# A search for missed counts made one short loop, and its flag read ahead of the evacuations

## The chip, the cores and the metric

One core of one Trainium2 chip runs the whole program. The time is the device time of one execution in microseconds. Five engines take part, each with its own instruction stream: TensorE (PE in the profile; PEld are its weight loads), VectorE (DVE), ScalarE (ACT), GpSimd (POOL) and SyncE (SP), which issues the transfers. A letter q behind a name (DVEq) means what the engine's sequencer does itself: semaphores, branches, register loads, drains.

## The reference

A layer norm, multi-head attention with 16 x 1024 rows of 256 and 8 heads, and a gated feed-forward layer. In the attention only the upper half of each row of scores counts: everything below the 512th largest is masked before the softmax.

```python
scores = jnp.einsum('bhnd,bhmd->bhnm', q, k) / jnp.sqrt(jnp.float32(hd))   # N = 1024, hd = 32
topk_vals = jax.lax.top_k(scores, k_value)[0]                              # k_value = 512
threshold = topk_vals[..., -1:]
scores = jnp.where(scores < threshold, jnp.float32(-1000000000.0), scores)
attn = jax.nn.softmax(scores, axis=-1)
out = jnp.einsum('bhnm,bhmd->bhnd', attn, v)
```

Around it: `x + attention(layernorm(x))`, then `x + ffn(layernorm(x))`.

## The kernel before

Three stages run one after the other: `project` (queries, keys, values and a first guess `shift` of each row's threshold), `attend` (128 groups, one for each head of each batch) and `finish` (output projection and feed-forward). The change is in `attend` alone, on VectorE.

`attend` is a software pipeline. In iteration k, group k+1 is in stage a, group k in stage b, group k-1 in stage c and group k-2 in stage d, written in the code as `do_a` to `do_d`; every engine has one function `iteration`. Eight tiles t of 128 query rows by 1024 keys make a group.

- Stage a: TensorE makes scores into `ps_s[t % 2]` (`scores(t)`, L1233 and L1235), two buffers. VectorE's `evacuate(t)` (L1117) copies them to `Z` and frees the buffer. ScalarE then counts, with the sign of Z minus the guess, how many lie above it (`first`, L946).
- Stage b: two more counts on ScalarE (`second`, `third`, also L946), each after a Newton step of GpSimd on the guess.
- Stage c: from the third count GpSimd makes the miss of each row, `e5`, and the flag's input `miss` (L813 to L819). A row is missed when its count is over 7 off. VectorE reduces `miss` to one number (`reduce_flag`, L1016 to L1020), reads it into a register with four loads (`load_flag`, L1011 and L1012) and branches on it (L1154). If it is zero the search is skipped. Then `exact` tells GpSimd to go on: it computes distances to the guess, Y (`distances(t)`, L806, a ring of four buffers, so tile t needs tile t-4 ranked); VectorE turns their bits (L1123) and takes the 8 nearest (`rank`, L1128); from these comes `near` (L1210) and on GpSimd the exact threshold `thr` (L929).
- Stage d: VectorE's `drop(t)` makes the mask M from Z and `thr` (L1107). TensorE adds scores and mask in `ps_d` (`distance(j)`, three buffers, L1252 to L1257), ScalarE takes the exponent (L969), TensorE multiplies by the values (`products(t)`, fp32, L1268).

VectorE's order in an iteration is written out by hand: `drop` 0 to 3, reduction of the flag, `drop` 4 to 7, `evacuate` 0 and 1, wait for the flag and read it, the search or the jump over it, a drain that reports `exact`, `evacuate` 2 to 5, then turns, ranks and `evacuate` 6 and 7, then `near`. TensorE's is `scores` 0 and 1, `distance` 0 to 2, and then in turn `scores(2+i)`, `distance(3+i)`, `products`. ScalarE's is the eight second counts with exponents 0 to 3 behind counts 4 to 7, the first counts with exponents 4 to 9, the third counts with exponents 10 to 15. The next iteration's `drop` needs `thr` of this one.

The search before has a first step of its own (a narrowing of the bracket `lo`, `hi`, half a Newton step, and `exact_counts`: eight counts of 1024 elements on VectorE, each followed by a drain), a second flag, a second branch over the rest (L1170), and then a loop of up to three searches written out, two by Newton and one by halving. `run` unrolls 30 iterations into one loop body and runs it four times, with the rest ahead and behind it, so each iteration's code holds its own copy of the search.

The branch and what stands behind it:

```python
                    load_flag()
                    with dve.If(dve.snap(bad) > 0):
                        ...
                    dve.drain().then_inc(exact, 1)
```

Of the kernel before, what the change touches and what calls it, by code (L numbers as in the profile page):

```python
# [6 lines left out]
I32 = mybir.dt.int32  # L7
ALU = mybir.AluOpType
# [3 lines left out]
P = 128  # L12
B, N, D = 16, 1024, 256
H, HD = 8, 32
KEEP = N // 2
T = N // P
# [12 lines left out]
SPACING = 0.5 * (2.0 * 3.141592653589793) ** 0.5 / N / 1.1  # L29
REACH = 7  # L30
# [8 lines left out]
MARGIN = 2.0 ** -10  # L39
# [522 lines left out]
def attend(nc, qs, ks, vs, shifts, att):  # L562

    ctx = ExitStack()
    with ctx:
        def sb(name, shape, dt=F32):
            return ctx.enter_context(nc.sbuf_tensor(name, shape, dt))
# [29 lines left out]
        shift = two(sb, "shift", [P, T])  # L597
# [18 lines left out]
        YRING = 4  # L616
# [10 lines left out]
        pick = sb("pick", [P, T], I32)  # L627
        half_c = sb("half_c", [P, T])


# [368 lines left out]
        def _(dve):  # L999
# [4 lines left out]
            def iteration(k, par, z, steady=False):  # L1004
# [4 lines left out]
                def load_flag():  # L1009
                    for q in range(4):  # L1010
                        dve.load(regs[q], bad_int[HD * q:HD * q + 1, 0:1])  # L1011
                    dve.reg_mov(bad, dve.snap(regs[0]) + dve.snap(regs[1]) + dve.snap(regs[2]) + dve.snap(regs[3]))  # L1012
# [6 lines left out]
                    dve.drain()  # L1019
                    return nc.vector.reduce_max(bad_int[:, :], bad_row[:, :], AX_X)  # L1020

                def exact_counts(at_t):
                    for t in range(T):
                        nc.vector.tensor_scalar(Y[t % YRING][:, :], zo[:, t, :], at_t[:, t:t + 1], None, ALU.is_gt,
                                                ALU.add, accum_out=cnt[:, t:t + 1])
                        dve.drain()
                    nc.vector.tensor_scalar(e5[:, :], cnt[:, :], 0.5 - KEEP, None, ALU.add)
                    dve.drain()

                def judge():  # L1030
                    nc.vector.tensor_tensor(miss_sq[:, :], e5[:, :], e5[:, :], ALU.mult)
                    dve.drain()
                    nc.vector.tensor_scalar(miss[:, :], miss_sq[:, :], WINDOW, None, ALU.is_gt)
                    dve.drain()

                def narrow():

                    nc.vector.tensor_scalar(pick[:, :], e5[:, :], float(REACH), None, ALU.is_gt)
                    dve.drain()
                    nc.vector.copy_predicated(lo[:, :], pick[:, :], p[:, :])  # L1040
                    dve.drain()
                    nc.vector.tensor_scalar(pick[:, :], e5[:, :], -float(REACH), None, ALU.is_lt)
                    dve.drain()
                    nc.vector.copy_predicated(hi[:, :], pick[:, :], p[:, :])
                    dve.drain()
                    nc.vector.tensor_tensor(wide[:, :], hi[:, :], lo[:, :], ALU.subtract)
                    dve.drain()

                def settle():

                    nc.vector.tensor_tensor(tnew[:, :], wide[:, :], tol[:, :], ALU.is_le)
# [4 lines left out]
                    nc.vector.copy_predicated(e5[:, :], pick[:, :], half_c[:, :])  # L1056
                    dve.drain()
                    nc.vector.tensor_tensor(tnew[:, :], wide[:, :], tol[:, :], ALU.is_gt)
                    dve.drain()
                    nc.vector.tensor_tensor(miss[:, :], miss[:, :], tnew[:, :], ALU.mult)  # L1060
                    dve.drain()

                def half_newton():

                    nc.vector.tensor_tensor(tnew[:, :], e5[:, :], shift[old][:, :], ALU.mult)
                    dve.drain()
                    nc.vector.tensor_tensor(tnew[:, :], tnew[:, :], miss[:, :], ALU.mult)
                    dve.drain()
                    nc.vector.scalar_tensor_tensor(tnew[:, :], tnew[:, :], 0.5 * SPACING, p[:, :], ALU.mult, ALU.add)
                    dve.drain()  # L1070

                def search(by_newton):
                    if by_newton:

                        half_newton()
                        nc.vector.scalar_tensor_tensor(edge[:, :], wide[:, :], MARGIN, lo[:, :], ALU.mult, ALU.add)
                        dve.drain()
                        nc.vector.tensor_tensor(tnew[:, :], tnew[:, :], edge[:, :], ALU.max)
                        dve.drain()
                        nc.vector.scalar_tensor_tensor(edge[:, :], wide[:, :], 1.0 - MARGIN, lo[:, :], ALU.mult, ALU.add)  # L1080
                        dve.drain()
                        nc.vector.tensor_tensor(tnew[:, :], tnew[:, :], edge[:, :], ALU.min)
                    else:
                        nc.vector.scalar_tensor_tensor(tnew[:, :], wide[:, :], 0.5, lo[:, :], ALU.mult, ALU.add)
                    nc.vector.tensor_copy(pick[:, :], miss[:, :])
                    dve.drain()
                    nc.vector.copy_predicated(p[:, :], pick[:, :], tnew[:, :])
                    dve.drain()

                    nc.vector.tensor_copy(err[:, :], e5[:, :])  # L1090
                    nc.vector.tensor_scalar(pick[:, :], miss[:, :], 0.0, None, ALU.is_equal)
                    dve.drain()
                    exact_counts(p)
                    nc.vector.copy_predicated(e5[:, :], pick[:, :], err[:, :])
                    dve.drain()
                    judge()
                    narrow()
                    settle()
                    reduce_flag()
                    dve.drain()  # L1100
                    load_flag()
# [42 lines left out]
                if do_d:  # L1144
                    for t in range(4, T):
                        drop(t)
                if do_a:
                    for t in range(2):
                        evacuate(t)
                if do_c:  # L1150
                    dve.wait_ge(flag_ready, k)
                    dve.sem_inc(passed_dve, 1)
                    load_flag()
                    with dve.If(dve.snap(bad) > 0):  # L1154

                        dve.drain()
                        nc.vector.tensor_scalar(lo[:, :], shift[old][:, :], 0.25, None, ALU.mult)
                        nc.vector.tensor_scalar(hi[:, :], shift[old][:, :], 1.75, None, ALU.mult)
                        nc.vector.tensor_scalar(tol[:, :], shift[old][:, :], TINY, None, ALU.mult)
                        dve.drain()  # L1160
                        narrow()
                        half_newton()
                        nc.vector.tensor_copy(p[:, :], tnew[:, :])
                        dve.drain()
                        exact_counts(p)
                        judge()
                        reduce_flag()
                        dve.drain()
                        load_flag()
                        with dve.If(dve.snap(bad) > 0):  # L1170

                            narrow()
                            with dve.While(lambda: dve.snap(bad) > 0):
                                search(True)
                                with dve.If(dve.snap(bad) > 0):
                                    search(True)
                                    with dve.If(dve.snap(bad) > 0):
                                        search(False)
                            dve.drain()
                        dve.drain()  # L1180
# [479 lines left out]
```

## Time and profile before

| | |
|---|---|
| three runs | 6445.81, 6458.01 (median), 6458.14 us |
| the profiled execution | 6447.76 us, its span 6446.0 us |
| busy: PE | 4869.0 us (76%) |
| busy: DVE | 4913.0 us (76%) |
| busy: ACT | 5027.7 us (78%) |
| busy: POOL | 3435.0 us (53%) |
| `attend` | from about 620 to 5,780 us |

Times of one instruction count from the start of the span. A line of a group of instructions gives the number, the shortest, median and longest duration in ns, and the first and last start in us. In the timeline each line has start, duration, engine, line, operation, output and inputs, number of instructions merged, and in brackets the idle time of the engine before it with what ended it. Busy shares are means over stages, and an engine that is not the bottleneck may well be idle.

### The profile page before, as it was taken

What the parts mean: (1) busy time and instruction counts of PE and PEld (TensorE: products, weight loads), DVE (VectorE), ACT (ScalarE), POOL (GpSimd) and SP (SyncE); (2) the same over time, 40 slices, a digit from 0 to 9 for tenths busy, and PEclk for the clock granted to TensorE, in tenths of its full rate; (3) what the DMA queues carried; (4) which work ended last, traced back from release to release, by engine and by line L of the source; (5) the groups of instructions that cost most, each with busy time, mean ns of one, the idle gap of its engine ahead of it and who ended that gap; (6) DMA issues with size and microseconds to landing.
All of it is one profiled execution on the core that took longest, in us unless ns stands there. A gap on an engine that the chain in (4) does not pass through costs nothing. (4 is left out here: it accounts for less than half of the span.)

```text
span 6446.0 us, 105175 instructions
## 1 busy us (share of the span) xinstructions
PE 4869.0 (76%) x24652; PEld 2261.9 (35%) x24652; DVE 4913.0 (76%) x8051; ACT 5027.7 (78%) x8882; POOL 3435.0 (53%) x6900
## 2 busy tenths in 40 slices
PE   7876676777777777777777777677777777767888
PEld 4443222333332332323333333233333333325665
DVE  6674877888887888878888888788788788755665
ACT  3434988999998998989999999899999899852333
POOL 2222655666665655656666666566666566542221
PEclk9888888988888888888888889888888898878899
DMA  4342111111111111111111111111111111113332
GB/s 147 141 164 97 49 42 46 48 49 50 51 50 41 49 51 41 50 43 49 50 49 51 50 48 48 47 48 48 48 51 50 42 51 50 41 38 110 113 115 76
DMA packets 398148, 400.03 MB, mean 62 GB/s; under 512 B 206320, under 2 KB 273904, under 8 KB 397296
## 3 DMA queue, kind: packets, MB, share of 16 engines
q1 hardware_dynamic: 397296, 391.50, 19.4%
q14 instruction: 663, 5.43, 0.3%
q8 instruction: 189, 3.10, 0.2%
HBM read 288.36 MB, written 102.24 MB: 61 GB/s over the span
## 5 line engine op out<-in xcount | busy, mean ns | idle before, releaser
L946 ACT ACTIVATE sign_out<-Z,tneg 128x1024 bf16<-128x1024 f32 x3072 | 3510.0, 1144 | 189.4 <-DVE Z L1117 163.5
L1117 DVE TENSOR_SCALAR_CACHE_REDUCE Z<-ps_s,shift_in 128x1024 f32<-128x1024 f32 x1024 | 1299.4, 1280 | 602.7 <-PE ps_s L1235 559.5
L806 POOL TENSOR_SCALAR Y<-Z,y_scale,y_bias 128x1024 f32<-128x1024 f32 x1024 | 1398.7, 1373 | 221.7 <-issue 180.1
L969 ACT ACTIVATE PR<-ps_d 128x512 f32<-128x512 f32 x2048 | 1211.7, 592 | 357.5 <-PE ps_m L1268 202.3
L1252 PE MATMUL ps_d<-qa,ka 128*128 128x512 bf16 x2048 | 873.5, 427 | 759.3 <-DVE M L1107 624.1
L1268 PE MATMUL ps_m<-PR,v_in 128*64 128x512 f32 x4096 | 1160.7, 646 | 347.5 <-ACT PR L969 347.5
L1128 DVE MAX8 cand<-Y 128x8 f32<-128x1024 f32 x1024 | 1234.5, 1215 | 0.0
L1233 PE MATMUL ps_s<-ka,qa 128*128 128x512 bf16 x2048 | 885.3, 432 | 204.8 <-DVE Z L1117 158.6
L1123 DVE TENSOR_SCALAR Y<-Y 128x1024 int32<-128x1024 int32 x1024 | 776.6, 758 | 191.1 <-POOL Y L806 191.1
L1257 PEld LDWEIGHTS ps_d<-identb,M 128*128 128x128 bf16 x8192 | 705.3, 107 | 599.8 <-issue 203.7
L1257 PE MATMUL ps_d<-identb,M 128*128 128x128 bf16 x8192 | 881.5, 236 | 0.0
L1254 PE MATMUL ps_d<-qb,kb 128*128 128x512 bf16 x2048 | 868.9, 424 | 0.0
L1235 PE MATMUL ps_s<-kb,qb 128*128 128x512 bf16 x2048 | 865.4, 423 | 0.0
L1107 DVE TENSOR_SCALAR M<-Z,thr 128x1024 bf16<-128x1024 f32 x1024 | 700.5, 748 | 89.4 <-POOLq L930 80.6
L1252 PEld LDWEIGHTS ps_d<-qa,ka 128*128 128x128 bf16 x2048 | 210.9, 103 | 1414.7 <-issue 517.3
L946 ACT ACTIVATION_READ_ACCUMULATOR sign_out<-Z,tneg 128x1 f32 x3072 | 602.6, 196 | 0.0
L832 POOL TENSOR_SCALAR below<-e 128x8 f32<-128x8 f32 x128 | 30.2, 236 | 900.3 <-DVEq L1181 900.3
L1233 PEld LDWEIGHTS ps_s<-ka,qa 128*128 128x128 bf16 x2048 | 222.9, 109 | 754.2 <-DVE Z L1117 370.9
L1268 PEld LDWEIGHTS ps_m<-PR,v_in 128*64 128x64 f32 x4096 | 208.6, 139 | 561.8 <-ACT PR L969 481.4
L1235 PEld LDWEIGHTS ps_s<-kb,qb 128*128 128x128 bf16 x2048 | 222.2, 108 | 173.2 <-issue 65.1
L1414 POOL TENSOR_TENSOR f_x<-f_x,f_bo 128x256 f32<-128x256 f32 x128 | 120.9, 982 | 267.7 <-DMA f_x<-in_L_attn_x_dram 267.7
L1254 PEld LDWEIGHTS ps_d<-qb,kb 128*128 128x128 bf16 x2048 | 214.7, 105 | 101.3 <-issue 22.4
(173 smaller groups left out, 5377.3 us busy)
## 6 DMA issues: line engine op xcount, KB each, us to landing
qa<-q_parts SPq DMA_DIRECT2D x512, 128.0 KB
ka<-k_parts SPq DMA_DIRECT2D x256, 128.0 KB
ka<-k_parts SPq DMA_DIRECT2D x512, 64.0 KB
qb<-q_parts SPq DMA_DIRECT2D x256, 128.0 KB
kb<-k_parts SPq DMA_DIRECT2D x512, 64.0 KB
q_parts<-p_qp SPq DMA_DIRECT2D x16, 1536.0 KB, 5.2
k_parts<-p_kp SPq DMA_DIRECT2D x16, 1536.0 KB, 5.2
att<-oT SPq DMA_DIRECT2D x256, 66.0 KB
```

The costliest lines, as they stand in the source:

```text
L806: nc.gpsimd.tensor_scalar(Y[t % YRING][:, :], zo[:, t, :], y_scale[:, t:t + 1], y_bias[:, t:t + 1], ALU.mult, ALU.add).then_inc(y_ready, 1)
L946: nc.scalar.activation(sign_out[t % 2][:, :], source[:, t, :], ACT.Sign, bias=at[:, t:t + 1], scale=BELOW, accum_out=acc[r][:, t:t + 1]).t ...
L969: nc.scalar.activation(PR[j % PRING][:, :], ps_d[j % DB][:, :], ACT.Exp, scale=SCALE).then_inc(exp_done, 1)
L1117: nc.vector.tensor_scalar(zn[:, t, :], ps_s[t % 2][:, :], shift_in[old][:, t:t + 1], None, ALU.add, ALU.max, accum_out=top[:, t:t + 1]).th ...
L1123: nc.vector.tensor_scalar(y, y, TURN_BITS, None, ALU.bitwise_xor).then_inc(turned_y, 1)
L1128: nc.vector.max(cand[:, t, :], Y[t % YRING][:, :]).then_inc(ranked, 1)
L1233: nc.tensor.matmul(ps_s[t % 2][:, s], qa[new][:, t * P:(t + 1) * P], ka[new][:, s], start=True, stop=False)
L1235: last = nc.tensor.matmul(ps_s[t % 2][:, s], qb[new][:, t * P:(t + 1) * P], kb[new][:, s], start=False, stop=True)
L1252: nc.tensor.matmul(ps_d[j % DB][:, :], ka2[par][:, t * P:(t + 1) * P], qa2[par][:, s], start=True, stop=False)
L1254: nc.tensor.matmul(ps_d[j % DB][:, :], kb2[par][:, t * P:(t + 1) * P], qb2[par][:, s], start=False, stop=False)
L1257: last = nc.tensor.matmul(ps_d[j % DB][:, i * P:(i + 1) * P], M[:, nh * (T // NB) + i, t * P:(t + 1) * P], identb[:, :], start=False, stop ...
L1268: last = nc.tensor.matmul(ps_m[h * COLS:(h + 1) * COLS, :], v_in[par][:, t, :], PR[(NB * t + h) % PRING][:, :], start=(t == 0), stop=(t == ...
```

## The change

The search becomes one function of one pass, `search`, run in a `While` loop directly inside the branch. It narrows both ends of the bracket, makes a half Newton step, or a halving in every third pass (`turns`), counts, keeps the rows that were not missed, and makes the flag again. The first step of its own, the second branch and the three written-out passes are gone. Of the eight drains between the counts only one is left, ahead of the reuse of the buffers Y, and one behind the last count. On VectorE the wait for the flag, its loads, the branch and the report of `exact` now stand directly behind `drop` 7, ahead of `evacuate` 0 and 1, and `exact` is raised by a plain semaphore increment in place of a drain with an increment.

```diff
-                def exact_counts(at_t):
+                def search():
+                    nc.vector.tensor_scalar(pick[:, :], e5[:, :], float(REACH), None, ALU.is_gt)
+                    nc.vector.tensor_scalar(pick_hi[:, :], e5[:, :], -float(REACH), None, ALU.is_lt)
+                    nc.vector.tensor_tensor(tnew[:, :], e5[:, :], shift[old][:, :], ALU.mult)
+                    nc.vector.tensor_scalar(turns[:, :], turns[:, :], 1.0, None, ALU.add)
+                    dve.drain()
+                    nc.vector.copy_predicated(lo[:, :], pick[:, :], p[:, :])
+                    nc.vector.copy_predicated(hi[:, :], pick_hi[:, :], p[:, :])
+                    nc.vector.scalar_tensor_tensor(tnew[:, :], tnew[:, :], 0.5 * SPACING, p[:, :], ALU.mult, ALU.add)
+                    dve.drain()
...
+                    nc.vector.copy_predicated(p[:, :], pick_hi[:, :], tnew[:, :])
+                    dve.drain()
                     for t in range(T):
-                        nc.vector.tensor_scalar(Y[t % YRING][:, :], zo[:, t, :], at_t[:, t:t + 1], None, ALU.is_gt,
+                        if t == YRING:
+                            dve.drain()
+                        nc.vector.tensor_scalar(Y[t % YRING][:, :], zo[:, t, :], p[:, t:t + 1], None, ALU.is_gt,
                                                 ALU.add, accum_out=cnt[:, t:t + 1])
-                        dve.drain()
...
                     reduce_flag()
                     dve.drain()
                     load_flag()
...
-                if do_a:
-                    for t in range(2):
-                        evacuate(t)
                 if do_c:
                     dve.wait_ge(flag_ready, k)
                     dve.sem_inc(passed_dve, 1)
                     load_flag()
+
                     with dve.If(dve.snap(bad) > 0):
...
+                        nc.vector.tensor_copy(turns[:, :], iota8[:, :, 0])
                         dve.drain()
-                        narrow()
-                        half_newton()
-                        nc.vector.tensor_copy(p[:, :], tnew[:, :])
+                        with dve.While(lambda: dve.snap(bad) > 0):
+                            search()
                         dve.drain()
-                        exact_counts(p)
-                        judge()
-                        reduce_flag()
-                        dve.drain()
-                        load_flag()
-                        with dve.If(dve.snap(bad) > 0):
-
-                            narrow()
-                            with dve.While(lambda: dve.snap(bad) > 0):
-                                search(True)
-                                with dve.If(dve.snap(bad) > 0):
-                                    search(True)
-                                    with dve.If(dve.snap(bad) > 0):
-                                        search(False)
-                            dve.drain()
-                        dve.drain()
-                    dve.drain().then_inc(exact, 1)
+                    dve.sem_inc(exact, 1)
+                if do_a:
+                    for t in range(2):
+                        evacuate(t)
                 if do_a:
                     for t in range(2, 6):
                         evacuate(t)
```

## Rows read from the trace of the kernel before

**Rows 1.** Busy time of PE, PEld, DVE, ACT, POOL in nine groups; clock, DMA share, GB/s.
```profile
2510.20:2858.90 348.70, 272.55 (x1440) 112.14 (x1440) 282.43 (x433) 322.75 (x586) 218.80 (x468) 0.89 0.16 49
```

**Rows 2.** Waits: who waited for whom, us in total, times, longest us.
```profile
POOL below L832 <- DVEq L1181: 900.3, 128, 25.9
...
ACT PR L969 <- PE ps_m L1268: 202.3, 262, 2.3
...
DVE Y L1123 <- POOL Y L806: 191.1, 136, 6.7
...
ACT PR L969 <- PE ps_d L1257: 152.7, 148, 8.3
...
POOL e L813 <- ACT sign_out L946: 89.6, 83, 7.3
```

**Rows 3.** VectorE and its sequencer from flag to `exact`, one group (3030.5 to 3037).
```profile
L1020 DVE TENSOR_REDUCE bad_int<-bad_row x1: 187/187/187, 3030.8 to 3030.8; 128x1 int32<-128x32 f32 x1
...
L1011 DVEq TENSOR_LOAD <-bad_int x4: 309/414/522, 3031.6 to 3033.0; - x4
...
L1154 DVEq COMPARE_BRANCH  x1: 72/72/72, 3033.6 to 3033.6; - x1
...
L1181 DVEq DRAIN  x1: 96/96/96, 3036.7 to 3036.7; - x1
...
L1117 DVE TENSOR_SCALAR_CACHE_REDUCE Z<-ps_s,shift_in x2: 1279/1280/1281, 3033.6 to 3034.8; 128x1024 f32<-128x1024 f32 x2
```

**Rows 4.** Timeline of all engines around the same group, 3010 to 3040.
```profile
3012.32 1.22 DVE L1128 MAX8 cand<-Y 128x8 f32<-128x1024 f32 x1
...
3013.51 3.40 POOL L806 TENSOR_SCALAR Y<-Z,y_scale,y_bias 128x1024 f32<-128x1024 f32 x2 [0.37 <-issue]
...
3020.64 0.74 DVE L1123 TENSOR_SCALAR Y<-Y 128x1024 int32<-128x1024 int32 x1 [1.85 <-POOL Y L806]
...
3026.65 1.13 ACT L946 ACTIVATE sign_out<-Z,tneg 128x1024 bf16<-128x1024 f32 x1
...
3027.03 0.20 POOL L929 TENSOR_TENSOR thr<-near_z,tref 128x8 f32<-128x8 f32 x1
...
3027.58 0.64 POOL L813 TENSOR_SCALAR e<-acc 128x8 f32<-128x8 f32 x1 [0.35 <-issue]
...
3035.24 0.60 ACT L969 ACTIVATE PR<-ps_d 128x512 f32<-128x512 f32 x1 [1.22 <-PE ps_d L1257]
...
3036.27 0.63 PE L1233 MATMUL ps_s<-ka,qa 128*128 128x512 bf16 x1
...
3036.95 0.24 POOL L832 TENSOR_SCALAR below<-e 128x8 f32<-128x8 f32 x1 [5.90 <-DVEq L1181]
...
3038.22 1.28 DVE L1117 TENSOR_SCALAR_CACHE_REDUCE Z<-ps_s,shift_in 128x1024 f32<-128x1024 f32 x1 [2.14 <-PE ps_s L1235]
...
3039.50 0.60 ACT L969 ACTIVATE PR<-ps_d 128x512 f32<-128x512 f32 x1 [0.93 <-PE ps_d L1257]
```

**Rows 5.** A loop's jump and next instruction on VectorE: 30 iterations, then 72 instructions.
```profile
L690 DVEq COMPARE_BRANCH  x1: 72/72/72, 2053.3 to 2053.3; - x1
L690 DVEq FUSED_REGOPS  x1: 63/63/63, 2056.1 to 2056.1; - x1
...
L1515 DVEq COMPARE_BRANCH  x1: 56/56/56, 5958.0 to 5958.0; - x1
L1515 DVEq FUSED_REGOPS  x1: 63/63/63, 5958.2 to 5958.2; - x1
```

**Rows 6.** DMA queue of instructions, whole span: packets, MB, share of 16 engines.
```profile
q14 instruction: 663, 5.43, 0.3%
```

**Rows 7.** A group with a search (842 to 866): its counts, the second branch, what follows.
```profile
L1024 DVE TENSOR_SCALAR_CACHE_REDUCE Y<-Z,p x8: 1278/1279/1280, 847.3 to 857.0; 128x1024 f32<-128x1024 f32 x8
...
L1170 DVEq COMPARE_BRANCH  x1: 74/74/74, 861.9 to 861.9; - x1
...
L1180 DVEq DRAIN  x1: 92/92/92, 864.6 to 864.6; - x1
```

More of the change, by code:

```diff
@@ L626, in attend @@
         lo, hi, wide, tol = sb("lo", [P, T]), sb("hi", [P, T]), sb("wide", [P, T]), sb("tol", [P, T])
-        pick = sb("pick", [P, T], I32)
+        pick, pick_hi = sb("pick", [P, T], I32), sb("pick_hi", [P, T], I32)
+        edge_hi, middle, turns = sb("edge_hi", [P, T]), sb("middle", [P, T]), sb("turns", [P, T])
         half_c = sb("half_c", [P, T])
@@ L1020, in reduce_flag @@
                     return nc.vector.reduce_max(bad_int[:, :], bad_row[:, :], AX_X)
-                def exact_counts(at_t):
+                def search():
[8 more added lines that the diff above has]
+                    dve.drain()
+                    nc.vector.tensor_tensor(wide[:, :], hi[:, :], lo[:, :], ALU.subtract)
+                    nc.vector.tensor_scalar(pick[:, :], turns[:, :], 2.5, None, ALU.is_gt)
+                    dve.drain()
+                    nc.vector.scalar_tensor_tensor(edge[:, :], wide[:, :], MARGIN, lo[:, :], ALU.mult, ALU.add)
+                    nc.vector.scalar_tensor_tensor(edge_hi[:, :], wide[:, :], 1.0 - MARGIN, lo[:, :], ALU.mult, ALU.add)
+                    nc.vector.scalar_tensor_tensor(middle[:, :], wide[:, :], 0.5, lo[:, :], ALU.mult, ALU.add)
+                    dve.drain()
+                    nc.vector.tensor_tensor(tnew[:, :], tnew[:, :], edge[:, :], ALU.max)
+                    nc.vector.copy_predicated(turns[:, :], pick[:, :], iota8[:, :, 0])
+                    dve.drain()
+                    nc.vector.tensor_tensor(tnew[:, :], tnew[:, :], edge_hi[:, :], ALU.min)
+                    dve.drain()
+                    nc.vector.copy_predicated(tnew[:, :], pick[:, :], middle[:, :])
+                    nc.vector.tensor_copy(pick_hi[:, :], miss[:, :])
+                    dve.drain()
+                    nc.vector.copy_predicated(p[:, :], pick_hi[:, :], tnew[:, :])
+                    dve.drain()
@@ L1023, in exact_counts @@
                     for t in range(T):
-                        nc.vector.tensor_scalar(Y[t % YRING][:, :], zo[:, t, :], at_t[:, t:t + 1], None, ALU.is_gt,
+                        if t == YRING:
+                            dve.drain()
+                        nc.vector.tensor_scalar(Y[t % YRING][:, :], zo[:, t, :], p[:, t:t + 1], None, ALU.is_gt,
                                                 ALU.add, accum_out=cnt[:, t:t + 1])
-                        dve.drain()
-                    nc.vector.tensor_scalar(e5[:, :], cnt[:, :], 0.5 - KEEP, None, ALU.add)
@@ L1028, in exact_counts @@
                     dve.drain()
-                def judge():
+                    nc.vector.tensor_scalar(err[:, :], cnt[:, :], 0.5 - KEEP, None, ALU.add)
+                    dve.drain()
+                    nc.vector.copy_predicated(e5[:, :], pick_hi[:, :], err[:, :])
+                    dve.drain()
                     nc.vector.tensor_tensor(miss_sq[:, :], e5[:, :], e5[:, :], ALU.mult)
+                    nc.vector.tensor_tensor(tnew[:, :], wide[:, :], tol[:, :], ALU.is_le)
                     dve.drain()
@@ L1033, in judge @@
                     nc.vector.tensor_scalar(miss[:, :], miss_sq[:, :], WINDOW, None, ALU.is_gt)
-                    dve.drain()
-                def narrow():
-                    nc.vector.tensor_scalar(pick[:, :], e5[:, :], float(REACH), None, ALU.is_gt)
-                    dve.drain()
-                    nc.vector.copy_predicated(lo[:, :], pick[:, :], p[:, :])
-                    dve.drain()
[L1042 to L1047, printed above, removed]
@@ L1049, in settle @@
-                def settle():
-                    nc.vector.tensor_tensor(tnew[:, :], wide[:, :], tol[:, :], ALU.is_le)
                     dve.drain()
@@ L1056, in settle @@
                     nc.vector.copy_predicated(e5[:, :], pick[:, :], half_c[:, :])
+                    nc.vector.copy_predicated(miss[:, :], pick[:, :], iota8[:, :, 0])
                     dve.drain()
[L1058 to L1073, printed above, removed]
-                        half_newton()
[L1076 to L1092, printed above, removed]
-                    exact_counts(p)
-                    nc.vector.copy_predicated(e5[:, :], pick[:, :], err[:, :])
-                    dve.drain()
-                    judge()
-                    narrow()
-                    settle()
                     reduce_flag()
```

7 lines of the change are left out of this document (removed).

## The prediction

> **What bounds the kernel now.** I read the slices by time first: the attention stage (`attend`) fills some 5,160 of the 6,446 us, and the diff touches only it. It runs one iteration per head, so the next view is the busy time of a stretch of nine of them without a search: 348.7 us, 38.7 us a group, of which ScalarE works 322.75 us, 35.9 a group, and VectorE 282.4 [rows 1]. ScalarE is nearest to full, but it stands idle 2.9 us a group. So the question is what it waits for, and whether the change reaches that.
>
> The waits answer [rows 2]. ScalarE's exponents wait 202.3 us in all for the fp32 products of TensorE (`ps_m`); nothing here touches that. They wait 152.7 us for distances (`ps_d`), which stand behind the masks of VectorE. GpSimd waits 900.3 us, 7.0 a group, for `exact`, which VectorE reports after its flag has been read. VectorE waits 191.1 us for GpSimd's Y, and GpSimd's L813 waited for ScalarE's third count in 83 of 128 groups; in the other 45 the threshold `thr` came last. So two chains run nearly level: ScalarE's own (third count, L813 to L819, flag, masks 4 to 7, distance, exponent), and GpSimd's (exact, Y, rank, near, thr, masks).
>
> Now the place of the edit, instruction by instruction [rows 3]. The flag is written at 3031.0. Its four register loads begin some 0.55 us later and run while VectorE's pipeline is still making masks, so the sequencer runs ahead of the arithmetic. The branch starts at 3033.6 and takes 0.07, just as mask 7 ends and evacuation 0 starts. **The next instruction in program order, the drain that reports `exact`, starts only at 3036.7.** Evacuations 0 and 1, issued ahead of the branch, run from 3033.6 to 3036.1 [rows 3]; the drain waits 0.6 us longer than they take, so they are not what it waits for. Some 3.0 us after a skipped search nothing can be issued on VectorE. The same pair of lines stands in all 120 groups that skip, 2.7 to 3.15 us apart. Two evacuations hide it from VectorE today; it is not hidden from GpSimd, whose L832 starts at 3036.95 [rows 4].
>
> What is that gap? A jump of VectorE back over the thirty unrolled iterations costs the same, from 2053.4 to 2056.1, but the jump back over the short loop of the last stage, 72 instructions by the trace, costs 0.15 us, 5958.05 to 5958.2 [rows 5]. The queue for instructions moved 663 packets of 8.2 KB [rows 6], and in every skipping group one of them starts about 1 us after the branch. I conclude that a jump to code that isn't at hand fetches it.
>
> **The change part by part.**
> (1) *Flag read ahead of the evacuations.* The waits and register work of the two evacuations, now between flag and loads, go behind the branch: the loads begin 0 to 0.5 us earlier, I take 0.45.
> (2) *No drain ahead of `exact`.* The drain itself is 0.1 us [rows 3]: 0.1 earlier.
> (3) *The skipped code shrinks.* Counted from the source and the trace, the old branch skips one counting block (65 instructions) and three searches of about 80 each, some 300. The new skips about 80 (four setups, one search of 71, two jumps, drains). The nearest rows are L1170, which skips the three searches alone, about 240, and costs 2.7 us [rows 7], and the 72-instruction loop with 0.15 us, backward [rows 5]. Bounds for the new skip: 0.1 and 3.1 us. I take 0.2, since its length is next to the short loop's and both long ones are three times as long.
> The Trainium skill (Runtime: NRT & Kernel Launch, Instruction fetch mechanics) says that instructions are fetched in 16 KiB blocks of 256, two at a time, and that a taken branch stalls if its target is outside these. By its figures a jump over 300 would mostly land in the second block and be free; the trace has it dear every time, with 8.2 KB packets. By either size 80 is short; the estimate above doesn't use it.
> (4) *Evacuations 0 and 1 move behind the branch*, and what is queued behind them: TensorE's scores 2 needs evacuation 0, distance 3 stands behind scores 2 on TensorE, and ScalarE's exponent 3 needs that. With (3) at 0.2 us evacuation 0 starts by about 3033.9, 0.3 later than now, and ends near 3035.2; scores 2 starts at 3036.27 today because of distances 1 and 2 [rows 4]. It costs nothing: 1 us of cover is left.
>
> So `exact` comes 0.45 + 0.1 + 2.8 = 3.3 us earlier. What does that bring? GpSimd's Y 4 and 5 reuse buffers and need ranks 0 and 1. In the group shown rank 1 ends at 3013.54, and the two distances run 3013.51 to 3016.91 [rows 4], so the second can start some 1.6 us earlier, not 3.3. Y 6 then comes 1.6 us earlier, and VectorE's 1.85 us wait at 3020.64 almost goes, and thr with it. L813 starts at 3027.58, behind thr, though ScalarE was through with its thirds at about 3026.7 (it begins the next sign at 3026.65, and L813 follows a finished count by 0.2). So L813 gains 0.65 us and no more: **next late is ScalarE's own third count.** Behind it flag, masks 4 to 7 and distance 1 come 0.65 earlier, and exponents 1 and 3, which waited 1.22 and 0.93 us, wait less [rows 4].
> Sum for groups without a search: the floor is 45 groups x 0.65 = 29 us. The ceiling is the whole wait for distances, 152.7. GpSimd's four small operations up to the flag also run partly free of masks that share their time, which the other groups gain too, 0 to 0.6 us each. I take 50, one third of the way up, since L813 already follows ScalarE in 83 groups.
> (5) *The search*, run in 8 groups (64 counts [rows 7]). Counts with a drain start 1.39 us apart (847.3 to 857.0 for eight), evacuations without one 1.20 [rows 3]: six drains fewer save 1.1 us. The long jump at L1170, 2.7 us until 864.6 [rows 7], becomes two near ones. Other small steps come out even (14 drained steps against 15). Against that evacuations 0 and 1, 2.4 us, no longer lie beside anything and ScalarE stands until they are done. Bounds +2.5 and -4 us a search; I take -1, -8 in all.
> (6) Some branches will sit within 3 us behind a border of fetched blocks, where the next one isn't there yet: 12 groups x 0.8 = +10 at most estimated; I take it whole.
> Sum: -50 - 8 + 10 = -48 us. The profiled execution took 6,447.8 us (span 6,446.0) and becomes 6,400. The three runs have their median at 6,458.0, 10.2 above it, so I forecast **6,410 us**.
>
> **The rivals.**
> *A. Near jump, 6,410 (6,355 to 6,445): 0.66.* As above.
> *B. The jump still costs 2.7 us (slower).* A forward jump has no near row: all near ones here go backward, to code that just ran. Then nothing hides the gap. The branch ends 0.45 earlier, evacuation 0 starts at about 3036.4 and ends at 3037.7; scores 2 starts 1.4 us later than 3036.27, exponent 3 with it, about 3.2 us behind, as now (3036.27 to 3039.50). In groups where ScalarE doesn't wait today it loses 2.2, in others 1.4 less what it regains; on average 1.3 us x 120 = +155. Searches gain two far jumps, 2 x 2.7 x 8 = 43, less 8. That gives 6,648 (6,570 to 6,700). It decides when evacuation 0 ends after about 3036.2, that is, from a jump of 1.3 us on. The page named above speaks for A here, the fetch after every jump of the trace for B. 0.13.
> *C. Only part of the jumps are near.* The 80 instructions end in the next block in a good half of the groups, and if that one isn't fetched ahead these pay as in B: 0.5 x 155 less half of 50 gives 6,458 + 52 + 10 = 6,520 (6,475 to 6,570). 0.09.
> *D. Exact comes early and nothing follows.* GpSimd has another late step (rank 1 gates Y 5, and in some groups today with no slack), ScalarE's third count is late everywhere, and the 45 groups find the same wait again. 6,455 (6,445 to 6,471). Also the case that earlier GpSimd work collides with VectorE's masks and evacuations. 0.12.
>
> **How the numbers follow.** 6,410 is A's. The range 6,355 to 6,530 takes in A's (floor and half the ceiling), D and the larger part of C, and leaves out B and a little of A's and C's ends, near 0.2. About 0.2%, 13 us, is what a measurement of this kernel can tell from no change. Faster: A, 0.66. Same: D, 0.12. Slower: B and C, 0.22. A's own range is 6,355 to 6,445.
>
> **What would show it.** In the profile after, the instruction behind the flag's branch starts within 0.3 us of its end (A), after 2.7 us (B), or both kinds appear (C). GpSimd's wait at `below` falls from 7.0 to about 3.7 us a group in A, and stays within 0.6 in B. L813 follows ScalarE's third count in nearly all groups, and the 152.7 us for `ps_d` fall to about 100 in A; in D they stay. In B VectorE idles 2.7 us ahead of evacuation 0 and the first exponents wait over 3 us a group. Exactly eight searches, each one turn, must be seen; a second turn would cost about 19 us each and would make the forecast wrong, as would ScalarE's waits moving to the products.

## The result, and the profile after

| | before | after |
|---|---|---|
| median | 6,456.2 us (4 runs) | 6,304.4 us (4 runs) |
| profiled execution: span | 6,446.0 us | 6,306.5 us |
| mean granted clock of TensorE | 0.874 | 0.888 |

The ratio of the runs is 0.977, interval 0.9754 to 0.9785: 152 us less. Forecast were 6,410 us in a range from 6,355 to 6,530, and the result lies below it. The direction was right; the size was three times what I forecast.

The waits of the changed kernel, columns as in [rows 2] (its lines are L833 for L832, L814 for L813, L970 for L969, L1099 for L1123, L1093 for L1117):

```profile
POOL below L833 <- DVEq L1139: 503.5, 128, 21.7
...
ACT PR L970 <- PE ps_d L1218: 200.4, 125, 19.0
...
ACT PR L970 <- PE ps_m L1229: 185.2, 261, 1.4
...
DVE Y L1099 <- POOL Y L807: 128.4, 133, 4.8
...
POOL e L814 <- ACT sign_out L947: 98.3, 124, 7.2
...
ACT sign_out L947 <- DVE Z L1093: 36.8, 4, 35.0
```

GpSimd's wait for `exact` is 3.9 us a group in place of 7.0. Its L814 now follows ScalarE's third count in 124 of 128 groups, where it was 83. The wait for `ps_d` seems to have grown, 152.7 to 200.4, but its longest is now 19.0: in the eight searching groups ScalarE stands at exponent 3 for 18.7 us each, since evacuation 0 is behind the search. Before, it stood there at a sign behind evacuation 2, and that wait (`sign_out` for `Z`) was 163.5 us in all and is 36.8. Without the eight, `ps_d` costs about 50 us in place of 150.

VectorE and its sequencer from flag to evacuation 0, one group of the changed kernel, the lines that answer to [rows 3]:

```profile
L1021 DVE TENSOR_REDUCE bad_int<-bad_row x1: 186/186/186, 3044.9 to 3044.9; 128x1 int32<-128x32 f32 x1
...
L1012 DVEq TENSOR_LOAD <-bad_int x4: 309/417/525, 3045.2 to 3046.7; - x4
...
L1128 DVEq COMPARE_BRANCH  x1: 72/72/72, 3047.3 to 3047.3; - x1
...
L1139 DVEq EVENT_SEMAPHORE  x1: 21/21/21, 3047.5 to 3047.5; - x1
...
L1093 DVE TENSOR_SCALAR_CACHE_REDUCE Z<-ps_s,shift_in x2: 1280/1282/1284, 3047.8 to 3049.0; 128x1024 f32<-128x1024 f32 x2
```

The loads begin 0.1 us behind the flag (0.55 before), and `exact` is raised 0.1 us behind the branch where it took 3.0; in most groups it is 0.45. All 120 skipping groups have the short gap. Evacuation 0 starts 0.4 us behind the branch. The instruction queue moved fewer packets, where [rows 6] had 663:

```profile
q14 instruction: 480, 3.93, 0.2%
```

The timeline of the same group, which answers to [rows 4]:

```profile
3041.09 0.20 POOL L930 TENSOR_TENSOR thr<-near_z,tref 128x8 f32<-128x8 f32 x1
...
3041.95 0.34 POOL L814 TENSOR_SCALAR e<-acc 128x8 f32<-128x8 f32 x1 [0.66 <-ACT sign_out L947]
...
3047.70 0.24 POOL L833 TENSOR_SCALAR below<-e 128x8 f32<-128x8 f32 x1 [2.57 <-DVEq L1139]
...
3049.30 0.60 ACT L970 ACTIVATE PR<-ps_d 128x512 f32<-128x512 f32 x1 [0.27 <-PE ps_d L1218]
...
3051.82 1.28 DVE L1093 TENSOR_SCALAR_CACHE_REDUCE Z<-ps_s,shift_in 128x1024 f32<-128x1024 f32 x1 [1.51 <-PE ps_s L1196]
```

thr is ready early and L814 waits for ScalarE. Exponent 1 waits 0.27 us, and exponent 3 not at all (1.22 and 0.93 before).

**Where the time went.** I measure a group from the end of one third count of ScalarE to the next. Before, 70 of 118 groups took 37.7 us on average, **41 took 40.6** (called slow from here on), and 7 searched, 58.1, the eighth lying outside the stretch. After, 108 took 37.6, 3 took 41.2, and 7 searched, 57.5. So the change takes away the slow groups: 38 x 2.9 us = 110, 8 x 0.6 for the searches, and 0.15 us in each ordinary group, some 17. That is 132 of the 139.5 us between the two profiled executions. The three slow groups that are left lie where the unrolled loop jumps back (the first at the jump of [rows 5]), and they are slow in every run. In a slow group ScalarE waited 0.9 us longer at exponent 1 than in an ordinary one, 0.8 at exponent 3, 0.6 at the copy of the product and 0.3 at signs.

What makes a group slow shows in the start of GpSimd's L813. When all is ready for it, it starts 0.29 us behind the end of ScalarE's third count. Before the change it started more than 0.45 us behind it, late, at the head of every slow group, typically at 0.95, and of 4 of the 70 ordinary ones. **So a lateness of some 0.65 us goes with 2.9 us.** After the change it is late at the three loop jumps alone.

What a slow group looks like shows in the busy time of ten us behind the masks: first the slow group of [rows 4] and the two after it in the kernel before (columns as in [rows 1]; the clock stands third from the end),

```profile
3030.40:3040.40 10.00, 8.11 (x34) 3.94 (x35) 6.87 (x14) 7.85 (x15) 2.94 (x10) 0.55 0.28 85
3069.20:3079.20 10.00, 6.73 (x40) 3.51 (x40) 7.53 (x14) 10.00 (x19) 2.96 (x11) 0.83 0.29 86
3107.50:3117.50 10.00, 6.79 (x40) 3.63 (x42) 8.01 (x15) 9.67 (x19) 3.06 (x11) 0.82 0.31 86
```

then three groups in a row of the kernel after:

```profile
3006.80:3016.80 10.00, 7.79 (x39) 3.99 (x42) 8.01 (x14) 9.76 (x19) 5.17 (x15) 0.66 0.29 85
3044.40:3054.40 10.00, 7.84 (x41) 4.00 (x42) 8.05 (x14) 9.73 (x19) 5.46 (x16) 0.66 0.29 84
3081.90:3091.90 10.00, 7.79 (x39) 3.99 (x42) 8.02 (x14) 9.80 (x19) 5.18 (x15) 0.66 0.28 83
```

In the slow group TensorE had idled 3.6 us ahead of the masks, had the low clock (1.2 GHz) nearly throughout, 0.55, and ScalarE worked 7.85 us of ten. After, these three are alike: 0.66, and 9.8 us of work. Over the whole stretch before the change, all but one of the slow groups away from the loop's jumps had under 0.60 in the ten us behind mask 3, and no ordinary group had. A slow group spent 12 us at the low clock, an ordinary one 6. That the clock comes with the slow groups doesn't yet say which causes which; e7 below tries it.

### The profile page after: what moved, and what is told of

It is laid out like the page before. It is cut to its first block and busy times, and to the rows that moved or that the text cites. A ratio compares the mean times of both kernels' runs of the same rounds, so it can differ in the third digit from the quotient of the medians.

```text
span 6306.5 us, 104903 instructions
## 1 busy us (share of the span) xinstructions
PE 4680.3 (74%) x24252; PEld 2237.2 (35%) x24652; DVE 4885.3 (77%) x8179; ACT 5025.0 (80%) x8882; POOL 3409.9 (54%) x6900
## 5 line engine op out<-in xcount | busy, mean ns | idle before, releaser
L947 ACT ACTIVATE sign_out<-Z,tneg 128x1024 bf16<-128x1024 f32 x3072 | 3515.1, 1147 | 59.2 <-DVE Z L1093 36.8
L1093 DVE TENSOR_SCALAR_CACHE_REDUCE Z<-ps_s,shift_in 128x1024 f32<-128x1024 f32 x1024 | 1301.6, 1281 | 570.4 <-PE ps_s L1196 506.2
L807 POOL TENSOR_SCALAR Y<-Z,y_scale,y_bias 128x1024 f32<-128x1024 f32 x1024 | 1326.2, 1301 | 514.9 <-DVE cand L1104 376.3
L970 ACT ACTIVATE PR<-ps_d 128x512 f32<-128x512 f32 x2048 | 1217.2, 594 | 388.0 <-PE ps_d L1218 200.4
L1229 PE MATMUL ps_m<-PR,v_in 128*64 128x512 f32 x4096 | 1119.3, 625 | 349.4 <-ACT PR L970 349.4
L1213 PE MATMUL ps_d<-qa,ka 128*128 128x512 bf16 x1793 | 744.0, 415 | 686.8 <-DVE M L1083 586.4
L1194 PE MATMUL ps_s<-ka,qa 128*128 128x512 bf16 x1919 | 785.9, 410 | 212.7 <-DVE Z L1093 166.9
L1196 PE MATMUL ps_s<-kb,qb 128*128 128x512 bf16 x2048 | 818.5, 400 | 20.3 <-issue 19.6
L1099 DVE TENSOR_SCALAR Y<-Y 128x1024 int32<-128x1024 int32 x1024 | 730.2, 713 | 128.4 <-POOL Y L807 128.4
L833 POOL TENSOR_SCALAR below<-e 128x8 f32<-128x8 f32 x128 | 30.4, 237 | 503.5 <-DVEq L1139 503.5
```

The lines of the kernel that those rows point to most:

```text
L807: nc.gpsimd.tensor_scalar(Y[t % YRING][:, :], zo[:, t, :], y_scale[:, t:t + 1], y_bias[:, t:t + 1], ALU.mult, ALU.add).then_inc(y_ready, 1)
L947: nc.scalar.activation(sign_out[t % 2][:, :], source[:, t, :], ACT.Sign, bias=at[:, t:t + 1], scale=BELOW, accum_out=acc[r][:, t:t + 1]).t ...
L970: nc.scalar.activation(PR[j % PRING][:, :], ps_d[j % DB][:, :], ACT.Exp, scale=SCALE).then_inc(exp_done, 1)
L1099: nc.vector.tensor_scalar(y, y, TURN_BITS, None, ALU.bitwise_xor).then_inc(turned_y, 1)
L1194: nc.tensor.matmul(ps_s[t % 2][:, s], qa[new][:, t * P:(t + 1) * P], ka[new][:, s], start=True, stop=False)
L1196: last = nc.tensor.matmul(ps_s[t % 2][:, s], qb[new][:, t * P:(t + 1) * P], kb[new][:, s], start=False, stop=True)
```

## Experiments on the jump and on the place

**e1: the place alone.** The kernel before with its long search, the evacuations behind the report, no drain.

```diff
-                if do_a:
-                    for t in range(2):
-                        evacuate(t)
                 if do_c:
                     dve.wait_ge(flag_ready, k)
...
-                    dve.drain().then_inc(exact, 1)
+                    dve.sem_inc(exact, 1)
+                if do_a:
+                    for t in range(2):
+                        evacuate(t)
```

> The kernel before with the place alone changed: flag read and branch ahead of evacuations 0 and 1, exact raised without a drain, the old search of some 300 instructions still skipped. Theory T (the length of the jump decides): the next instruction still comes 2.7 us after the branch, now with nothing to hide it. Evacuation 0 starts about 2.8 us behind the branch, GpSimd's wait for exact stays near 6.5 us a group, ScalarE's exponent 3 waits over 2 us in nearly every group: 6,560 to 6,650 us, slower than 6,456. Rival P (the place brings the gain, with the loads started earlier): 6,300 to 6,400.

Measured: 6,749.9 us, ratio 1.0458 (1.044 to 1.0475). Its sequencer lines in one group (branch, increment of `exact`, evacuations 0 to 2):

```profile
L1151 DVEq COMPARE_BRANCH  x1: 72/72/72, 3176.1 to 3176.1; - x1
...
L1178 DVEq EVENT_SEMAPHORE  x1: 21/21/21, 3178.9 to 3178.9; - x1
...
L1117 DVE TENSOR_SCALAR_CACHE_REDUCE Z<-ps_s,shift_in x3: 1280/1283/1284, 3179.2 to 3182.5; 128x1024 f32<-128x1024 f32 x3
```

and two of its waits:

```profile
DVE Z L1117 <- issue: 393.8, 126, 5.8
...
ACT PR L969 <- PE ps_d L1257: 503.4, 160, 20.9
```

The gap of 2.7 us is there without any drain and without evacuations in the pipeline, so it is the jump's. VectorE idles for it 3 us a group (`issue`), exponent 3 waits 2.6 us in the mean, a group takes 41.3 us. The place alone, without the short search, is 4.6% slower. It is even 100 us more than expected. Why is not shown: the clock over the span is lower, 0.855, but a group spends 9 us at the low clock, more than an ordinary one before the change (6) and less than a slow one (12), and L813 is late only at the three loop jumps.

**e2: the short search alone,** evacuations 0 and 1 ahead of the flag as before, and the old drain.

```diff
+                if do_a:
+                    for t in range(2):
+                        evacuate(t)
                 if do_c:
                     dve.wait_ge(flag_ready, k)
...
-                    dve.sem_inc(exact, 1)
-                if do_a:
-                    for t in range(2):
-                        evacuate(t)
+                    dve.drain().then_inc(exact, 1)
```

(the diffs from here on are against the changed kernel, where nothing else is said)

> The short search alone: evacuations 0 and 1 stay ahead of the flag, exact is still reported by a drain. Theory T: the gap behind the branch goes, but the drain now waits for evacuation 1, so exact comes about 2.5 us behind the branch in place of 3.0. GpSimd starts 0.5 us earlier, evacuation 2 isn't later: 6,400 to 6,450 us, a little faster than before. Rival S (the shorter search itself brings the gain, in the eight groups that search): 6,310 to 6,350.

Measured: 6,315.9 us, ratio 0.9786 (0.977 to 0.9803). My number was wrong by 100 us. The time lies in rival S's range, but not for its reason: the searching groups gain 2.7 us each here, 22 us of 138 (0.0214 x 6,453). The mechanism is as expected. The drain starts 0.1 us behind the branch and then waits 1.86 us for evacuation 1:

```profile
L1131 DVEq COMPARE_BRANCH  x1: 72/72/72, 3013.0 to 3013.0; - x1
...
L1142 DVEq DRAIN  x1: 1864/1864/1864, 3013.2 to 3013.2; - x1
```

GpSimd goes on 0.57 us earlier behind the flag than before the change, no more. **With that half microsecond comes the rest, some 115 us**: a group takes 37.9 us, and only 13 of 118 are slow. Whether GpSimd's earlier start does it, or VectorE being free of the jump, e2 can't tell; e4 to e6 can.

**e3: the same without the drain.**

```diff
-                    dve.drain().then_inc(exact, 1)
+                    dve.sem_inc(exact, 1)
```

(against e2)

> As the run with the short search alone, but exact is raised by a plain increment behind the branch, while evacuations 0 and 1, issued ahead of it, are still in VectorE's pipeline. Theory T: exact comes about 0.3 to 0.5 us later than in the changed kernel and evacuations 0 and 1 start 0.8 us earlier, so the time is that of the changed kernel or up to 20 us less, since in the eight searching groups they are again beside the search's start: 6,285 to 6,315 us. Rival P (the place ahead of the evacuations is needed): 6,380 or more.

Measured: 6,304.4 us, ratio 0.977 (0.9753 to 0.9786), the changed kernel's own time. Its searching groups take 55.3 us in place of 57.5, and eight groups that follow them are slow and give it back.

**e4: `exact` late.** Flag and branch ahead of the evacuations as in the change, the report by a drain behind them.

```diff
-                    dve.sem_inc(exact, 1)
                 if do_a:
                     for t in range(2):
                         evacuate(t)
+                if do_c:
+                    dve.drain().then_inc(exact, 1)
```

> The changed kernel with one thing undone: exact is reported by a drain behind evacuations 0 and 1, some 3 us later, while flag, loads, branch and evacuations stay where the change put them. Theory T with the gain from an early exact: the whole gain goes or more, 6,430 to 6,480 us. Rival F (VectorE being free of the fetch brings the gain, and GpSimd's start doesn't matter): 6,300 to 6,330.

Measured: 6,403.7 us, ratio 0.9926 (0.991 to 0.9943); 29 slow groups. It lies outside what both theories gave. Two thirds of the gain goes, with VectorE otherwise as in the change, so the start of GpSimd matters.

**e9, e10, e11: the length of the jump.** The changed kernel with 48, 100 and 176 drains at the end of the code that is skipped, one execution each and so without an interval:

```diff
                             search()
                         dve.drain()
+                        for _ in range(48):
+                            dve.drain()
```

> The changed kernel with 48 more drains at the end of the skipped code, so that the jump skips some 128 instructions in place of 80; the drains run only in the eight searching groups. Theory W (code is fetched in packets of 8.2 KB, some 128 instructions, and beside the block being run the next is at hand): a jump over 128 ends in the next block, still 0.2 us, 6,300 to 6,320 us. Rival D (what counts is a length between 80 and 240 as such): unknown, either near or far in all groups.

> As before with 100 drains, a jump over some 180 instructions. Theory W: it ends in the next block or in the one behind it, depending on where in a block the branch lies, which differs from group to group: some 40% of the groups show 2.7 us between branch and next instruction, the rest 0.2, and the time is 6,400 to 6,550 us. Rival D: all groups alike.

> As before with 176 drains, a jump over some 256 instructions, about as long as the one at the second branch of the kernel before. Theory W: it always ends two blocks on, 2.7 us in all groups, and with nothing beside it the time is that of the run with the place alone changed, 6,720 to 6,770 us. Rival D: the same, if the limit lies below 256.

| run | skipped, by my count | 2.7 us or more behind the branch | us |
|---|---|---|---|
| changed kernel | 80 | 0 of 120 | 6,304 |
| e9 | 128 | 0 of 120 | 6,356 |
| e10 | 180 | 40 of 120 | 6,493 |
| e11 | 256 | 120 of 120 | 6,780 |

Two groups of e10, one near and one far, branch and increment of `exact`:

```profile
L1128 DVEq COMPARE_BRANCH  x1: 72/72/72, 3212.5 to 3212.5; - x1
...
L1141 DVEq EVENT_SEMAPHORE  x1: 21/21/21, 3213.0 to 3213.0; - x1
...
L1128 DVEq COMPARE_BRANCH  x1: 72/72/72, 3249.9 to 3249.9; - x1
...
L1141 DVEq EVENT_SEMAPHORE  x1: 21/21/21, 3252.8 to 3252.8; - x1
```

There is nearly nothing between the two values: 0.1 to 0.55 us, or 2.7 and more; only e9 has three gaps between, of 1.4, 1.7 and 2.3. The same code jumps near in one copy of the unrolled body and far in another, so it isn't the length as such but where the target lies. One third far at 180 and none at 128 is what blocks of some 128 instructions give, with the block being run and the next at hand ((180-128)/128 = 0.41, with an exact count of 171 it would be 0.33). The near gaps fit this too: in the changed kernel 10 of the 30 copies in the loop body always show 0.15 us and the other 20 always 0.42 or more, as a target in the block being run and one in the next would, while in e9 and e10, whose jumps are as long as a block or longer, no gap is under 0.42. The Trainium skill (Runtime: NRT & Kernel Launch, Instruction fetch mechanics) has the same rule with blocks of 256 instructions, of which two are held. For VectorE the runs fit half of that size: with the page's a jump of 256 would nearly always have been near, and it was far 120 times of 120. The e9 row is 50 us above the changed kernel, of which the drains, run in the eight searches, account for 18 (59.7 us a search against 57.5). The others take 0.2 us a group more, with three more slow ones among them; why, I have not explained, and the expected 6,300 to 6,320 us was wrong. e10 lies in its expected range, e11 10 us above it.

## Experiments on how late GpSimd may be, and on TensorE's clock

**e5, e6: GpSimd late, VectorE untouched.** Seven, then nine small operations with drains on GpSimd behind its wait for `exact`:

```diff
                     pool.wait_ge(exact, k)
                     pool.sem_inc(passed_pool, 1)
+                    for _ in range(7):
+                        nc.gpsimd.tensor_scalar(side[:, :], p[:, :], 1.0, None, ALU.mult)
+                        pool.drain()
```

> The changed kernel with seven short operations of GpSimd, each with its drain, between exact and its first use: GpSimd goes on some 2.2 us later, VectorE and its order are untouched. Theory T (the lead of exact counts as a threshold: the run with the short search alone had exact at 6.0 us behind the flag's first operation and lost 0.2 us a group, before had 6.6 and lost 1.1): now about 5.8 us, so the time stays within 20 us of the changed kernel, 6,300 to 6,325. Rival L (each microsecond of exact counts alike): 80 us slower, 6,385.

> As the run with seven operations, but nine, so that GpSimd's first use comes some 2.9 to 3.2 us later than in the changed kernel, as late behind the flag as before the change. Theory T: a third of the groups takes 40.5 us again, 6,380 to 6,450 us. Rival F (the fetch on VectorE itself was the cost, GpSimd's start was not): 6,300 to 6,330.

Measured: e5 6,390.4 us, ratio 0.9897 (0.988 to 0.9913); e6 6,458.4 us, 1.0004 (0.9995 to 1.0014), 8 us above what I expected at most. The seven took 2.75 us and not 2.2, so e5 doesn't test what I wrote of it, and nine took 3.5. e6 shows the cause: with everything of the change in place but GpSimd's start, which is now 0.45 us later than before the change, **the whole gain is gone**. At the lateness of before, 6.58, the line between e5 and e6 in the table below gives 38.55 us a group against 38.8 measured, so up to 0.2 us a group, some 25 of the 152 us, may be the jump's own cost on VectorE. That the added operations disturb VectorE is unlikely, since e4, which has none, lies on the same line.

All runs together, by the time from the flag's first operation to GpSimd's first use of `exact` (means of the groups without a search):

| run | flag to GpSimd, us | a group, us | slow of 118 |
|---|---|---|---|
| changed | 3.54 | 37.7 | 3 |
| e3 | 4.01 | 37.8 | 10 |
| e2 | 6.01 | 37.9 | 13 |
| e5 | 6.29 | 38.35 | 27 |
| e4 | 6.33 | 38.4 | 29 |
| before | 6.58 | 38.8 | 41 |
| e6 | 7.03 | 38.9 | 42 |

(The 118 hold the 7 that searched; the means leave them out.) Up to 6.0 a later start costs 0.2 us, from 6.0 to 6.6 the group grows by 0.9 us. Rival L, by which each microsecond counts alike, falls with that. What follows on lengths is worked out and not tried. Two loops turn here. ScalarE's own takes 37.5 us, the ordinary group of the changed kernel. GpSimd's is, from its first use of `exact` to thr, 28.1 us at its shortest, 3.0 from thr to the flag's first operation (four masks lie between), and the figure of the table: 37.7 before, 37.1 in e2. By these sums the two were level within 0.2 us before, so that now one and now the other was late; in e2 GpSimd's is already the shorter by 0.4.

**e7, e8: TensorE kept at work.** The kernel before, and the changed one, with matmuls into buffers that the real ones then overwrite, ahead of the waits for the masks:

```diff
+WARM = (12, 5)
...
-                    if j < NB:
-                        pe.wait_ge(m_ready, T * g + T // NB * (nh + 1))
                     if j >= DB:
                         pe.wait_ge(exp_done, BLK * g + j - DB + 1)
                     elif j == 0 and (steady or k > 2):
                         pe.wait_ge(exp_done, BLK * g)
+                    for _ in range(WARM[j] if j < NB else 0):
+                        nc.tensor.matmul(ps_d[j][:, :], ka2[par][:, t * P:(t + 1) * P], qa2[par][:, s],
+                                         start=True, stop=True)
+                    if j < NB:
+                        pe.wait_ge(m_ready, T * g + T // NB * (nh + 1))
```

> The kernel before, with 12 matmuls of 128x512 into a free buffer of distances ahead of the wait for masks 0 to 3 and 5 ahead of that for masks 4 to 7; their results are overwritten. Theory K (TensorE idles ahead of the masks, its clock falls, and distances 1 to 3 and scores 2 then take half as long again, which is what doubles the cost of a late mask): the low clock goes from the stretch behind the masks, exponent 3's wait of 0.93 us goes in the slow groups, 6,370 to 6,430 us. Rival N (the clock adds nothing to the time): 6,450 to 6,480.

> The changed kernel with the same 12 and 5 matmuls ahead of the masks' waits. Theory K: distance 1 is done 0.6 us earlier, exponent 1's 0.26 us wait goes, and no more is left to win behind it: 6,265 to 6,300 us. Rival N: 6,300 to 6,320.

Measured: e7 6,350.1 us, ratio 0.9835 (0.9818 to 0.9851); e8 6,209.6 us, 0.9622 (0.9606 to 0.9638). Both are faster than theory K had it, so the clock costs more than I thought; rival N falls. Three groups of e7 in the ten us behind the masks:

```profile
3030.20:3040.20 10.00, 8.80 (x56) 4.09 (x55) 8.20 (x15) 9.21 (x18) 3.12 (x10) 1.00 0.29 85
3067.80:3077.80 10.00, 8.74 (x55) 4.14 (x54) 8.16 (x16) 9.08 (x17) 3.19 (x11) 1.00 0.31 86
3106.00:3116.00 10.00, 8.70 (x58) 4.21 (x57) 8.31 (x14) 9.16 (x19) 2.73 (x9) 1.00 0.29 85
```

and its waits:

```profile
DVE Y L1124 <- POOL Y L807: 326.9, 246, 6.2
...
ACT PR L970 <- PE ps_d L1261: 105.9, 101, 9.5
...
ACT PR L970 <- PE ps_m L1272: 99.5, 150, 2.3
...
ACT sign_out L947 <- POOLq L879: 73.5, 113, 7.4
```

The clock is 1.00 there (2.4 GHz) where it was 0.55 and 0.83. `exact` is as late as before the change, but only 6 groups are slow in place of 41, and the others take 37.9 us, about the 37.7 of GpSimd's loop. GpSimd's L814 was late, more than 0.45 us behind the third count, in 77 of 111 groups, more often than before (44), and 72 of these were not slow. VectorE now waits 326.9 us for Y and ScalarE in 113 groups for GpSimd's second step. So a late L814 is not enough for a slow group: when the clock is high, a late GpSimd costs no more than its lateness. The surcharge of the slow group, 0.75 us in the mean over all, needs the low clock. And the change still gains 140 us between e7 and e8, since ScalarE's loop has become shorter as well (36.8 us) and, by the same sums, GpSimd's in e7 is again the longer by as much.

**e12: all of it.** e3's order with the same matmuls.

> The short search with evacuations 0 and 1 ahead of the flag and exact raised without a drain, plus the 12 and 5 matmuls ahead of the masks' waits. Against the changed kernel with the same matmuls the searching groups gain 2.2 us each, and exact comes 0.5 us later. If that lead doesn't matter while TensorE's clock is high: 6,190 to 6,205 us. If GpSimd's chain is the one in charge there, as the two runs with the matmuls suggest (140 us apart), each group loses up to 0.5 us: 6,210 to 6,260.

Measured: **6,150.2 us, ratio 0.953 (0.9514 to 0.9546)**, the fastest of all and below what both theories gave. Nine groups without a search, columns as in [rows 1]:

```profile
2408.70:2735.30 326.60, 286.27 (x1593) 119.51 (x1593) 280.67 (x434) 319.89 (x586) 216.25 (x468) 0.96 0.18 53
```

That is 36.3 us a group (326.6 / 9) in place of 38.7 before (348.7 / 9), with the clock at 0.96 in place of 0.89. Against e8 the searching groups gain 2.2 us each, 18 us, and the others 0.36: evacuations 0 and 1 start 0.4 us earlier, and exponents 6 and 8 wait 0.3 us where e8 has 0.65. With the clock high the place ahead of the evacuations, which cost nothing in the change, is a loss of 0.4 us a group.

## Why the prediction was wrong in size

*What bounds.* Two chains nearly level, one through GpSimd and one of ScalarE: right, and L813's 83 against 45 groups marked them; 41 groups were slow. But "ScalarE is nearest to full" made me take its loop as the one in charge. The runs show that GpSimd's was as long or longer (37.7 us at its shortest), and that a loop 0.6 us shorter is all it takes.

*Part 1, loads earlier by 0.45:* they are. *Part 2, no drain:* 0.1 was not tried by itself; in e2, where the drain also waits for the evacuations, it holds GpSimd back by 2.0 us against e3 and costs 12 us of the run. *Part 3, the jump falls from 3.0 to 0.2 us:* right, 0.1 to 0.5 measured; e10 and e11 show both sides of the limit. *Part 4, the evacuations behind the branch cost nothing:* right (evacuation 0 starts 0.4 us behind the branch; e3 takes the same time). Only with a high clock does their place cost 0.4 us a group (e12). `exact` was to come 3.3 us earlier and comes 3.04.

**The step that failed is the term of the sum for groups without a search: 50 us, where about 145 were gained.** I took from one slow group that L813 would start 0.65 us earlier, 45 times, which is the floor of 29 us, and put the term at 50 by a third of the ceiling of 152.7, the whole wait for distances (a third of the way up from the floor would have been 70). The 0.65 us was the right size of the lateness and the wrong price for it: a slow group cost 2.9 us, and 38 of 41 went. The ceiling itself would have given 6,307 us, outside my range and next to the 6,304 measured, but by luck: the wait for distances fell by some 100 us outside the searches, and the rest came from other waits. The wait of exponents 1 and 3 stood in that very group, 2.15 us, beside a clock of 0.55 that I hadn't read; and the ceiling left out the copy of the product (68.8 us before, 28.5 after). e7 shows that the surcharge goes when the low clock goes, e6 that the gain hangs on GpSimd's start. Which part of the 2.9 us each wait would keep without the low clock isn't resolved: the copy's share, 0.6 us, is seen but was not tried by itself.

*Part 5, the searches:* -8 forecast; the eight together gained about 5. *Part 6, jumps just behind a block's border, +10:* there was none in 120. *Rivals:* B's mechanism is e1 and e11, at 6,750 and 6,780 us and not 6,648, for a reason that is not shown; C is e10 at 6,493; D didn't come: Y 5's gate at rank 1 had no slack in a third of the groups, but those weren't the ones that were late.

## What to carry to other kernels

When two loops between engines are nearly as long, compute the length of each from its own steps before pricing a lead: the gain of a lead is large until the longer loop has become the shorter, half a microsecond here, and nothing behind that. Price a late step by the period of the groups in which it is late against that of the others, and read the clock of both, rather than by the first wait that it moves. A skipped block of code costs 0.1 to 0.5 us if its end lies in the code at hand and 2.7 us or more if not; where it can't be made short, put work whose instructions are already issued beside the jump.

## What the runs showed of the hardware

- From a taken branch of VectorE to the next instruction, lengths by my count: over 80 instructions 0.1 to 0.5 us in all groups; over 128 the same in 117 of 120 and 1.4 to 2.3 us in three; over 180 2.7 us or more in 40 of 120, by its place in the program; over 256 and 300 2.7 us or more in all, mostly up to 3.15.
- VectorE's sequencer runs ahead of its arithmetic: four register loads and a branch run while four masks of 0.75 us are made, and an increment behind the branch is seen by GpSimd while the first of two evacuations issued earlier is running and the second is still to come (GpSimd goes on 0.6 us behind the branch's start in e3, 2.6 us in e2 with its drain).
- Seventeen matmuls a group whose results are thrown away took 95 us off the changed kernel: the clock of the span rose from 0.888 to 0.928, and with it fell the waits for distances and products.
